# Setup of a two-layer mixture-of-experts and attention kernel: down weights folded in the setup, finer load semaphores, part of the weight quantisation on GpSimd, a new timetable

**Profiler page.** One profiled execution on the slowest core, in us unless ns is written; L12 is line 12 of the kernel. 1 busy time (PEld: TensorE's weight loads), 2 busy tenths in 40 slices (PEclk: granted clock), 3 DMA queues, 4 the chain that ended last, 5 costly groups with the idle time before them and its releaser, 6 DMA issues.

```text
span 1716.1 us, 29312 instructions
## 1 busy us (share of the span) xinstructions
PE 1598.7 (93%) x9328; PEld 1143.7 (67%) x9328; DVE 1301.8 (76%) x3768; ACT 867.4 (51%) x2428; POOL 178.7 (10%) x149
## 2 busy tenths in 40 slices
PE   3797999999999999999999999999999999999975
PEld 2574777677766776677766776677766776665653
DVE  4795677878777877877777877778777878777753
ACT  1314455546465545646456545645457454566640
POOL 2002010110002000110002000110011100010000
PEclk8797999999999999999999999999999999999987
DMA  7870000000000000000000000000000000000000
GB/s 193 124 146 13 1 4 5 2 15 4 4 4 16 1 4 6 3 17 4 4 4 16 1 5 4 5 17 4 4 4 16 1 4 5 4 4 4 4 4 6
DMA packets 24410, 29.53 MB, mean 17 GB/s; under 512 B 2814, under 2 KB 19238, under 8 KB 24262
## 3 DMA queue, kind: packets, MB, share of 16 engines
q1 hardware_dynamic: 23056, 25.96, 6.9%
q0 software_dynamic: 576, 1.71, 0.4%
q10 hardware_dynamic: 630, 0.01, 0.0%
HBM read 18.23 MB, written 9.44 MB: 16 GB/s over the span
## 4 chain that ended last, share of the span: by engine, by line
PE 83%; DVE 5%; issue 4%; ACT 3%; POOL 0%; DVEq 0%; POOLq 0%; ACTq 0%
PE ring L1544 13%; PE ring L1697 9%; PE scores L1641 9%; PE attn_out L1663 9%; PE probs_t L1651 8%; PE ring L1557 8%; PE ring L1610 6%; PE ring L1680 6%; PE ring L1713 5%; PE attn_out L1668 3%; PE ring L1619 2%; PE ring L1705 1%; ACT sb_late L1439 1%; PE ring L1595 1%; DVE sb_late L1936 1%
## 5 line engine op out<-in xcount | busy, mean ns | idle before, releaser
L1936 DVE CUSTOM_DVE_ANT_0 sb_late<-scores,sb_toeplitz,sb_null_s 128x512 f32<-128x512 f32 (+3 forms) x512 | 269.8, 547 | 98.6 <-PE scores L1641 53.7
L1439 ACT ACTIVATE sb_late<-probs_t 128x256 f32<-128x256 f32 (+3 forms) x479 | 209.4, 437 | 254.4 <-PE probs_t L1651 235.4
L1435 ACT ACTIVATE sb_late<-sb_late,sb_minus_max 128x512 f32<-128x512 f32 (+3 forms) x512 | 284.2, 557 | 89.0 <-DVE sb_minus_max L1936 85.1
L1651 PE MATMUL probs_t<-sb_ident,sb_late 128*128 128x128 f32 x1280 | 235.6, 283 | 28.5 <-ACT sb_late L1439 27.2
L1651 PEld LDWEIGHTS probs_t<-sb_ident,sb_late 128*128 128x128 f32 x1280 | 155.0, 142 | 108.4 <-issue 76.3
L1663 PE MATMUL attn_out<-sb_late,sb_values 128*64 128x256 f32 x1280 | 169.9, 395 | 3.9 <-ACT sb_late L1439 3.9
L1557 PE MATMUL ring<-sb_down_w,sb_hidT 128*128 128x256 f32 x640 | 155.4, 382 | 0.0
L1339 POOL TENSOR_TENSOR sb_qss<-sb_qss,sb_minus_half 128x16 f32<-128x16 f32 x32 | 93.3, 2914 | 494.6 <-DVE sb_qss L1904 494.6
L1557 PEld LDWEIGHTS ring<-sb_down_w,sb_hidT 128*128 128x128 f32 x640 | 115.5, 190 | 17.3 <-issue 2.1
L1610 PE MATMUL ring<-sb_wq_w,sb_xnT 128*128 128x512 f32 x256 | 123.8, 609 | 1.5 <-DVE sb_q_low L1922 1.5
L1663 PEld LDWEIGHTS attn_out<-sb_late,sb_values 128*64 128x64 f32 x1280 | 83.1, 138 | 58.8 <-issue 28.1
(11 more groups left out here) (240 smaller groups left out, 2957.4 us busy)
## 6 DMA issues: line engine op xcount, KB each, us to landing
bias_rows<-sb_xnT SPq DMA_DIRECT2D x1, 5120.0 KB, 54.0
sb_x_tok<-in_x_dram SPq DMA_DIRECT2D x8, 512.0 KB, 4.7
sb_toeplitz<-bias_rows SPq DMA_DIRECT2D x16, 256.0 KB, 5.1
out_dram<-sb_late SPq DMA_DIRECT2D x32, 128.0 KB, 1.7
sb_stage<-in_L_cond_w_gate_dram SPq DMA_DIRECT2D x2, 512.0 KB, 6.1
sb_wq_w<-in_L_cond_Wq_dram SPq DMA_DIRECT2D x1, 1024.0 KB
sb_wout_w<-in_L_cond_Wout_dram SPq DMA_DIRECT2D x8, 128.0 KB
sb_down_w<-in_L_cond_w_down_dram POOLq DMA_DIRECT2D x1, 1024.0 KB, 11.7
```

Of the source, the lines that this page charges most:

```text
L1435: act.activation(prob[:, n % 3, 0:width], prob[:, n % 3, 0:width], ACT.Exp, scale=-1.0, bias=minus_max[:, n:n + 1], accum_out=row_sum[:, n ...
L1439: copy_probs(act, q, n, lambda out, in_: act.activation(out, in_, ACT.Copy))
L1651: mm = pe.transpose(probs_t[:, j * P:(j + 1) * P], prob[:, n % 3, j * P:(j + 1) * P], ident[:, :])
L1936: dve.tensor_tensor_reduce(prob[:, n % 3, 0:width], scores[n % 2][:, 0:width], toeplitz[:, h, SEQ - width:SEQ], -1.0, null_s[:, t % 2, 1, ...
```

**Old kernel.**

| | us |
|---|---|
| time, median of 3 | 1714.31 (1712.42 to 1716.41) |
| the profiled execution: time, span | 1718.08, 1716.1 |
| TensorE busy in the span | 1598.7 (93%) |
| VectorE busy | 1301.8 (76%) |
| ScalarE busy | 867.4 (51%) |
| GpSimd busy | 178.7 (10%) |
| 0 to 60 us: TensorE, VectorE busy | 24.9, 30.9 |
| 80 to 120 us: TensorE, VectorE busy | 39.2, 39.4 |
| 120 to 160 us: TensorE, VectorE busy | 29.4, 23.3 |
| 300 to 500 us: TensorE, VectorE busy | 194.9, 159.1 |

**Computes.**

```python
# layer 0: mixture of experts, then a linear layer with int4 weights and a low-rank term
scores = softmax((x @ wt.T + cond @ wg.T) / 2)            # 8 experts
top_w, top_idx = top_k(scores, 2); top_w /= top_w.sum()
y = sum over the 2 chosen e of top_w[e] * (leaky(x @ w_gate[e]) * (x @ w_up[e])) @ w_down[e]
y += leaky(x @ sw_gate) * (x @ sw_up) @ sw_down           # two shared experts of 128
x = x + y @ int4(kernel) + bias + (y @ a) @ b             # int4: round(w / s) * s, s = max|w| / 7

# layer 1: attention (16 heads of 64, one key/value head, causal, one null key), then a gated net in fp4
xn = ln(x, g_norm); q = l2norm(xn @ Wq) * q_scale; k, v = xn @ Wkv; k = l2norm(k) * k_scale
bias = two-layer net with ln and silu of the distance, 16 outputs    # relative position, same for all batches
attn = softmax(causal(q @ [null_k, k].T * 8 + [null_bias, bias])) @ [null_v, v]
a = ln(attn @ Wout, g_out)
x = x + fp4(silu(fp4(a) @ fp4(f_gate).T) * (fp4(a) @ fp4(f_up).T)) @ fp4(f_down).T   # fp4: blocks of 16
```

**Change tried.** The fold of the down weights (WD, WDr, WM, WMr) leaves the first section and is done in the setup by new functions. The loads there get semaphores of their own and another order; the null key's terms and the maximum over partitions come earlier, the position net is spread out. The position biases are made for 128 partitions (8 copies of 16 heads) and stored by 8 DMAs from 16 partitions each instead of one. Steps 5 to 8 of WF go to GpSimd. Queries come ahead of keys and values, and WT no longer waits for the last expert. `WANTED` has other numbers in the first four sections.

```diff
+COPIES = P // H
-        "WF": f"V{2 * F4H_TIMES[i % F4H]}", "WT": "T.45", "WTr": "A.53", "WD": "T.44", "WDr": "A.53", "WM": "T1.75", "WMr": "A.5",
+        "WF": f"G{F4G_TIMES[i % F4H]}" if i % F4H in F4G else f"V{2 * F4H_TIMES[i % F4H]}", "WT": "T.45", "WTr": "A.53",
+F4G = (5, 6, 7, 8)
+F4G_TIMES = (0, 0, 0, 0, 0, 3.5, 3.5, 3.5, 3.5)
-        return [("Er", i - half + 1), ("RW", 0), ("XB", 0), ("WMr", k // WGRP)] + (
+        return [("Er", i - half + 1), ("XB", 0)] + ([("RW", 0)] if i // 2 < NE else []) + (
-        "WT": [("WF", (min(i // 4, 2) + 1) * F4H - 1), ("D", 2 * EXPERTS[-1] + 1)] + ([("WT", i - 1)] if i else []),
+        "WT": [("WF", (min(i // 4, 2) + 1) * F4H - 1)] + ([("WT", i - 1)] if i else []),
-        "Q": [("NTr", 0), ("NTr", 1), ("KV", 1)] + ([("QT", i // 2 * 2 - 1)] if i > 3 else []),
-        "Qc": [("Q", i)], ..., "Qr": [("Qs", i), ("NL", (4 * i - 5) % (4 * TT))],
+        "Q": [("NTr", 0), ("NTr", 1)] + ([("QT", i // 2 * 2 - 1)] if i > 3 else []),
+        "Qc": [("Q", i)], ..., "Qr": [("Qs", i), ("KN", 0), ("NL", (4 * i - 5) % (4 * TT))],
...
 # setup, SyncE: the loads
+                    sp.dma_start(n_w1[:, :, :], w1.rearrange("(c p) n -> p c n", p=P)).then_inc(ld_w1, 16)
+                    sp.dma_start(down_w[:, 0:NE, :], w_down.rearrange("e m n -> m e n")).then_inc(ld_moe, 16)
...
-                    sp.dma_start(bias_rows[:, :, :], rows[:, :].unsqueeze(1).broadcast_to([H, P, SEQ + P]))\
-                      .then_inc(rows_stored, 16)
+                    for r in range(COPIES):
+                        sp.dma_start(bias_rows[:, r * H:(r + 1) * H, :],
+                                     rows[r * H:(r + 1) * H, :].unsqueeze(1).broadcast_to([H, H, SEQ + P]))\
+                          .then_inc(rows_stored, 16)
...
 # setup, ScalarE
+                    pos_hidden(0)
+                    down_transposed(0)
+                    high_part(0)
+                    high_part(1)
+                    down_transposed(1)
+                    down_combined(0)
...
+                    down_combined(4)
+                    pos_hidden(1)
...
 # setup, GpSimd
                     pos_pow(0)
-                    pool.dma_start(down_w[:, 0:NE, :], w_down.rearrange("e m n -> m e n")).then_inc(ld_moe, 16)
...
+                    pool.wait_ge(kmax_part, 1)
+                    pool.partition_all_reduce(kmax[:, 1:2], kmax[:, 0:1], P, bass.bass_isa.ReduceOp.max)\
+                        .then_inc(kmax_all, 1)
                     for c in range(DC):
                         pool.dma_start(kv_w[:, c, 0:2 * DH], wkv[c * P:(c + 1) * P, :]).then_inc(ld_attn, 16)
...
 # setup, TensorE
+                    def down_transposes(g):
+                        if g >= 3:
+                            pe.wait_ge(down_copied, g - 2)
+                        for k, e in enumerate(EXPERTS[g * WGRP:(g + 1) * WGRP]):
                             for c in range(DC):
+                                at = (k * DC + c) * P
+                                mm = pe.transpose(down_bank(g)[:, at:at + P], down_w[:, e, c * P:(c + 1) * P], ident[:, :])
+                        mm.then_inc(down_T, 1)
+                    def down_products(g):
+                        pe.wait_ge(down_copied, g + 1)
+                        if g >= 2:
+                            pe.wait_ge(down_kept, g - 1)
+                        for k in range(WGRP):
+                            for c in range(DC):
+                                at = (k * DC + c) * P
+                                mm = pe.matmul(scores[g % 2][:, k * D:(k + 1) * D], down_t[:, g % 2, at:at + P],
+                                               ffn0_w[:, c, :], start=(c == 0), stop=(c == DC - 1))
+                        mm.then_inc(down_made, 1)
...
+                    pe.wait_ge(ffn0_ready, 1)
+                    down_transposes(1)
+                    down_products(0)
+                    for g in range(2, NX // WGRP):
+                        down_transposes(g)
+                        down_products(g - 1)
+                    down_products(NX // WGRP - 1)
+                    pe.wait_ge(down_copied, NX // WGRP)
+                    pos_transposes(1)
...
+                        mm = pe.matmul(scores[0][:, :], w2_wide[:, c, :], phT[:, c, :], start=(c == 0), stop=(c == DC - 1))
...
 # main block
+        def quantise_weights(eng, i):
+            w, k = (n_gate, n_up, n_down)[i // F4H], i % F4H
...
+            fp4_step(k, eng, blocks(w.rearrange("p a b -> p (a b)")),
+                     blocks(q_buf[:, 0:w.shape[1] * w.shape[2]]), q_small)\
+                .then_inc(quant_step if k < F4H - 1 else quantised, 1)
...
+            run_sections(pool, "G", {"WF": weights_quantised, "XB": add_bias, "LN": ln_pow, "KN": k_pow, "Qs": q_pow,
```

More of the change, by code:

```diff
@@ new lines @@
+        "KTr": (31935,),
+        "KV": (-55144, -601062,),
+        "KVr": (-484201, 8585,),
+        "KX": (26959,),
+        "LN": (-466599,),
+        "LNX": (-328812,),
+        "LX": (1894,),
+        "NT": (341082, -345528,),
+        "NTr": (-35295, -40025,),
+        "Q": (-40739, -291290,),
+        "QT": (-247796, 153759,),
+        "QTr": (5724, 184796,),
+        "Qc": (-252646, -323809,),
+        "Qe": (-64291,),
+        "Qr": (402860,),
+        "Qs": (35720,),
+        "RT": (-173412,),
@@ new lines @@
+        "RTr": (-487617,),
+        "RW": (-529189,),
+        "WF": (-403471, -188918, -16395, -346229, -105131, 38666, -111100, -7687, -507561, -635892, 37291, -225782,
+               -2051, -121061, -343336, -55303, -175819, -95545, -42247, 37601, -84377, -298400, 70167, -532118,
+               -527640, 254549, 121179,),
+        "WT": (36486, 349432, 66246, -441500, -361392, -138572, -129243, 325329, -466147, -56034, 146481,),
+        "WTr": (-380389, -53889, -421916, -358345, -40281, -41849, -116093, 164350, -137360, -139523, 132456,),
@@ new lines @@
+        "XB": (-432148,),
+        "XT": (-70181, -482796,),
+        "XTr": (-148398, -454304,),
+    },
+    {
+        "D": (-378943, -31397, -6947, -272567, -165823, -148323, -6731, -50047, 15032, -143902, 59658, -168378, 22024,
+               -1173, -232185, -277365, -95480, -159887, 1025, -157862,),
+        "DE": (-177145, -359130, -162675, -84723, -179809, -137489, -122833, -60615, -293265, -184668, -142781,
+               -126851, 52878, -147556, 19241,),
+        "DN": (-217885, -159165, -67013,),
+        "DNr": (-354864, -83509, 14449,),
[12 rows of a table added]
+        "HTr": (-263661, -169067, 65404, -117557, 102882, -90216,),
+        "KEEP": (52208, 73314, 57563, -4395,),
+        "KN": (-56863,),
+        "KT": (-147440,),
+        "KTr": (-30626,),
+        "KV": (125623, -159878,),
+        "KVr": (-253689, -34680,),
+        "KX": (-122760,),
+        "LN": (-28372,),
+        "LN2": (-278396, -5322, -126636,),
+        "LNX": (117246,),
[11 rows of a table added]
+        "NTr": (-163443, -192314,),
+        "OE": (-179346, -126059, -2278, -281144, 14981, -129485, 9435, -172627, -165988, -127564, -127436, -161291,
+               145236, -219517, 265341,),
+        "PV": (-170688, -164536, -164524, -74137, -97204, -307781, -29849, -159229, -89542, 2966, -6760, -142019,
+               -371680, 89473, -117484,),
+        "Q": (127699, -318192, -368936, -52478, -27354, 9390, -51017, -294480,),
+        "QT": (10587, -11024, -137305, -145686, -49338, 31236, -130684, 77491,),
+        "QTr": (150225, -152512, -161671, -116997, -174300, -49519, -192974, 11678,),
+        "Qc": (-27751, -219913, -365837, -113240, -377334, -197864, -33055, -209721,),
+        "Qe": (11072, -49174, 27452, 80725,),
+        "Qr": (-27538, 11034, -171714, 102664,),
+        "Qs": (72526, -147759, -32982, -32674,),
+        "RB": (-104604, -292058, -274801, -156945, -50872, -65250, -225899, -241142, -137681, -234906, 64633, 82929,
+               -54755, -3760, 63041,),
+        "RT": (-31851,),
+        "RTr": (-58970,),
[21 rows of a table added]
+        "WNr": (-49140, -169839, -297924,),
+        "WO": (-150280, -154053, 24224,),
+        "WOr": (-229140, 74968, -121558,),
[11 rows of a table added]
+        "XQr": (-364824, -205508, -311615,),
+        "XT": (-352667, -29074,),
+        "XTr": (-171292, -130065,),
+    },
@@ new lines @@
+    {
[5 rows of a table added]
+        "DNr": (-37466, -296618, -148818, -465903,),
[13 rows of a table added]
+        "HTr": (-230630, -335736, -275647, -601057, 132256, -105044, -232204, -227657,),
+        "KEEP": (-289918, -361956, -242615, -84888,),
+        "KN": (57904,),
+        "KT": (130322,),
+        "KTr": (-19890,),
+        "KV": (-589588, -186986,),
+        "KVr": (-529737, -84216,),
+        "KX": (-166000,),
+        "LN": (-528857,),
+        "LN2": (-369291, -270036, -225355, -231440,),
+        "LNX": (-360369,),
[11 rows of a table added]
+        "NTr": (111426, 1483,),
+        "OE": (-7026, -4874, -143129, 13692, -182510, -306665, -449526, -612270, -551040, -161052, -70510, -413799,
```

(197 more changed lines are left out.)

263 lines of the change are left out of this document (60 added, 203 removed), and 372 rows, old and new, of the table WANTED.

**Estimate beforehand.** The prediction took TensorE and VectorE, both busy without gaps, to bound the expert stage, between a setup and about 30 us of short waiting steps. 11 + 6 + 4 + 1 = 22 us off 1714.3 gave 1692 us, range 1678 to 1706.

**After the run.** The edit hardly moved the run time (+0.35%).

The changed kernel takes 1720.39 us (median of 8 runs, 1716.37 to 1721.96), the kernel before 1713.81 us in the same job: a ratio of 1.0035, 95% interval 1.0024 to 1.0046. The prediction was 1692 us.

What follows compares the result with a forecast made beforehand.

Steps and rivals of the forecast that it cites:

- 11 from the expert stage: First batch's expert stage: fold products leave for the setup, four of nine quantisation steps go to GpSimd; 11 us saved.
- 6 from the setup: Setup before the batches: maximum over partitions moved ahead of GpSimd's loads, null chain pulled forward; ends about 6 us sooner.
- 4 from the queries: Before batch 0's attention: queries no longer wait for the keys' product of 4.18 us; 4 us counted once.
- 1 from the new order: Six equal middle batches: work unchanged, their new order counted as 1 us saved.
- strongest way to the other side: GpSimd holds VectorE back, setup 6 us longer, middle batches 1 us each: 1726 us; slower by over 0.2% at 0.07.
- the 14 us of the fold: Expert stage: five transpose and five product units folding down weights, 4.9 + 9.1 = 14 us of TensorE, moved to setup.
- The strongest rival of the prediction: Expert stage stays as long, GpSimd holding VectorE step for step; part of the 1726 us case, no chance of its own.

**Why the prediction was wrong.**

The forecast was 1692 us, a sum of 22 us off: 11 from the expert stage, 6 from the setup, 4 from the queries and 1 from the new order. The changed kernel took 1720.39 us beside 1713.81.

**The main cause: the end of the setup waited for SyncE's issues.** The step that failed was "the setup itself should end about 6 us sooner". The arithmetic did: its last copy ended at 53.8 us instead of 61.8. But the main block starts only when SyncE, too, has left the setup, and SyncE took 21.8 us to issue the position biases as eight stores of 640 KB, where one store of 5 MB had taken 0.64 us. All compute engines stood idle from then until 72.7 us, 9.6 us later than before. With the same eight stores issued at the start of the main block, the kernel took 1699.55 us instead of 1720.39, a ratio to the kernel before of 0.9906 instead of 1.0035. With one store in their place it took 1700.03 us. With eight stores put into the old kernel, that one went from 1716.35 to 1736.11 us (one run). No term of the prediction names the split store: it was put at nothing, without a reason.

The forecast's strongest way to the other side, 1726 us, came near the measured time, but not by its mechanism: it had the setup 6 us longer through more serial transposes, copies and products, and the last copy of the setup ended 8 us sooner. And the stores alone do not explain the whole miss. Without their hold the main block started 9.3 us sooner than before (53.75 against 63.04 us), and 1699.55 us lies inside the range of 1678 to 1706; but it would have been right by luck, as the stage (+7.9 us) and the part with the queries (+3.3) still went the wrong way, and the rest, 20.4 us shorter under the new order, made up for them.

**The expert stage did not give up the 14 us of the fold.** The forecast took the transposes and products that fold the down weights (the fold) for time of the expert stage, of which 11 us would be won. The removed transposes and products were sized rightly (3.8 + 9.9 us busy in the trace before). The time from the start of the main block to the layer norm rose from 63.6 to 71.7 us instead. What failed is the overlap: before, the fold filled the time in which VectorE prepared the experts' inputs, and the stage had TensorE busy for 61.8 of 62.6 us at a mean granted clock of 0.98, and VectorE for 60.8. After, TensorE was busy for 57.3 of 70.8 us at 0.82 and VectorE for 59.0. So TensorE's idle time rose by 12.7 us, and the products that were left were busy about 9 us longer, an estimate from 57.3 against 61.8 less 13.7: two equal products took 0.62 us where the granted clock was 1.00 and 1.05 us where it was 0.50. These two eat the 13.7 us of the fold and 8 more. How much of them a better order of the steps would give back was not tried.

One of the waits comes from GpSimd. VectorE's router steps stood behind GpSimd's quantisation: steps of 0.17 us took 3.20 and 3.09 us and ended with the GpSimd step that was under way, and TensorE then waited 6.7 us. With all quantisation on VectorE these steps took 0.16 and 0.17 us.

In most of these rows a VectorE step with both operands in SBUF was held by a GpSimd step, and one that reads PSUM was not (six steps took 2.60 us beside a GpSimd step, their usual 0.43 each). The Trainium skill, "SBUF — State Buffer", section "Who interferes with whom", says that a VectorE instruction with two SBUF inputs contends with a GpSimd instruction that reads SBUF, and that the one to issue second is blocked until the other ends; the trace agrees, with 88.32 + 3.20 = 91.52 us against GpSimd's 87.98 + 3.51 = 91.49. It agrees only in part beside GpSimd's first step, from 82.47 to 87.90 us: there one router step with two SBUF operands took 1.84 us, ended 1.3 us before GpSimd's, and the next took its usual 0.15. The same section of the Trainium skill counts `tensor_scalar` among the steps that can contend; here the application of the layer norm, a `tensor_scalar`, took 6.54 us beside two GpSimd steps and 1.38 us without them.

**The move to GpSimd was nearly free of effect.** The strongest rival of the prediction was that GpSimd holds VectorE back step for step and leaves the stage as long. With all quantisation on VectorE the stage became 8 us longer (80.0 us) and the part from the layer norm's statistics to the first scores 6 us shorter: 1721.39 us, ratio 1.0031, within the interval of the change. TensorE no longer waited 6.7 us behind the router, but 7.3 and 5.6 us behind VectorE's own quantisation. With the stores out of the way, GpSimd's version was 3.1 us faster (1699.55 against 1702.64). Both runs with all quantisation on VectorE had an order planned from numbers meant for GpSimd's lengths, so they are not the last word on where the steps belong.

**The queries did not come first.** 4 us were counted for queries that need not wait for the keys' product. The dependency went, but the timetable still placed the keys first: their 4.18 us run from 157.96 us, and the queries follow at 161.93. The part from the statistics to the first scores took 33.8 us instead of 30.4. Two steps of the layer norm lost 5.9 us there beside GpSimd (6.54 us for 1.38 and 0.92 for 0.17); with all quantisation on VectorE they lost nothing, and the part took 27.8 us, 2.6 less than before, with the keys still first. A removed dependency is only a permission; the order comes from the plan.

**The new timetable was worth far more than the 1 us it was given.** With the old numbers for batches 0 to 7 and the new first section, the changed kernel took 1734.65 us instead of 1720.39: 14.3 us in medians, 11.5 us by the ratios. In the traces the stretch from the first scores to the end takes 1559.0 us before, 1538.9 after, and 1559.1 after with the old numbers. Of these 20.1 us, 9.2 lie in five middle batches (977.4 us before, 968.2 after). In a middle batch at full clock TensorE did the same 1145 matmul instructions; its idle time fell from 4.3 us (193.6 - 189.3) to 2.7 (192.4 - 189.7). The batches with a lower granted clock took up to 196.9 us before and up to 194.4 after. The prediction gave the order 1 us because the work was unchanged.

So the sum had three terms of the wrong sign (start +9.6 for -6, stage +8.1 for -11, scores +3.4 for -4) and one far too small (by the medians about -14 for -1): in the measured medians +6.6 us where -22 was expected.

**What to carry to other kernels.**

At the end of a block, look at the engine that issues DMAs as at any other: here a store split into eight held that engine for 21.8 us, and all the others waited for it. One large store, or the eight issued behind the block's end, took that cost away (1700.03 and 1699.55 us), as the data are needed late. Before work is taken off an engine, see whether another one is as full in the same stretch; and give a new order of unchanged work a term of its own, read from the idle time in a repeated stretch.

**What the runs showed of the hardware.**

An issue by SyncE is not always short. The eight issues of 640 KB took 0.35 to 4.1 us each, median 3.2, when each had another 16 of the 128 partitions as its source (the changed kernel), and 0.35 to 4.7, median 4.6, when all had the same 16 (the old kernel with eight stores). A single issue of 5 MB at the same place took 0.65 us. What holds a later issue, bytes, descriptors or the number of stores, was not tried.

The store was slower from few partitions: from the same 16 it took about 54 us, as one DMA (50.0 to 104.0 us) or as eight (52.4 to 105.8 us); from all 128, as eight, about 35 us (49.7 to 84.3 us).

Short gaps were followed by a lower granted clock of TensorE in one place and not in another. In a middle batch before (same columns as the stretches of busy time in the result):

```profile
666.90:671.90 5.00, 3.89 (x32) 2.46 (x30) 4.82 (x13) 3.22 (x9) 0.00 (x0) 1.00 0.02 3
671.90:676.90 5.00, 3.51 (x22) 2.31 (x22) 4.64 (x14) 3.53 (x12) 0.00 (x0) 0.77 0.00 0
676.90:681.90 5.00, 5.00 (x38) 3.33 (x37) 3.23 (x10) 4.22 (x12) 0.00 (x0) 0.88 0.00 0
```

In the second of two stretches with gaps the mean granted clock was 0.77, and in the next, with TensorE busy throughout, still 0.88: it was at its lower level (0.50) from about 675 to 678 us. In a middle batch after, a stretch of 5 us with the same 3.88 us busy, with busy stretches on both sides, kept the full clock:

```profile
708.00:713.00 5.00, 3.88 (x30) 2.79 (x28) 4.30 (x13) 2.60 (x6) 1.28 (x2) 1.00 0.00 0
713.00:718.00 5.00, 5.00 (x43) 4.03 (x42) 4.46 (x17) 4.21 (x12) 0.00 (x0) 1.00 0.00 0
```

Gaps are not all that the clock followed. In the same batch before, it was at 0.50 from about 552 to 555 us too, with TensorE busy all the time, right behind the router's short products. That batch took 196.6 us where one at full clock took 193.6; what part of the 3 us belongs to either fall was not tried.
